# Weight products as four strips of moving columns, and earlier half stores of the last quads

## The chip, the cores and the metric

The kernel runs on the 8 cores of one Trainium2 chip, each with two of the 16 images. The metric is the device time of the slowest core in microseconds, the median of several executions.

## The reference

x is (16, 64, 64, 512) in f32. It is group-normalised (32 groups of 16 channels, over all tokens of an image) to y, and then, per image:

```
score    = softmax over tokens of y @ ch_wq            pooled = score-weighted mean of y     [512]
v        = pooled @ ch_wv + b                          [256]     (matrix 512 x 256)
z        = v @ ch_wz + b, layer norm, gamma, beta      [512]     (matrix 256 x 512)
channel  = sigmoid(z)                                  channel_out = channel * y
query    = softmax(mean(channel_out) @ sp_wq + b)      [256]     (matrix 512 x 256)
key      = sp_wv @ query                               [512]     (matrix 512 x 256, used transposed)
spatial  = sigmoid(channel_out @ key + const)          one number per token
out      = x + spatial * channel_out
```

Four products of one vector with a weight matrix (v, z, query, key) stand in each image's chain, one behind the other.

## The kernel before

Each core holds both images in on-chip memory, 32 tiles of 128 tokens x 512 channels per image, in 8 quads of 4 tiles. **Loading:** TensorE turns a quad by `turn` (one group per 128 channels, line 697) into PSUM, ScalarE copies it to a ring (line 584), VectorE takes statistics from it (`bn_stats`, line 907), and TensorE multiplies it with the score weights (`score`, line 708). **The chain of an image** is the list HOPS: `channels` (aggregate) to `groups`, `group_rs` (a power on GpSimd), the logits (line 746), the maximum, the probabilities, `weigh0` to `weigh3` (line 836: tiles weighed with probabilities, four strips of 32 output partitions side by side in the PSUM bank `wide`), `pool_cols` (transposes, line 771), then v, z, the channel weight, query, the u and w rows (broadcast over partitions into `wide` by line 722, and copied out by ScalarE, line 623), the key, its row and its bias. **Output:** for each quad TensorE turns tiles again, ScalarE scales and shifts them into the ring (line 590), `dots` (line 853) multiplies with the key in four strips, `cols` (line 862) turns the result, VectorE sums it and ScalarE makes gates; `back` (line 874) turns tiles back, and VectorE finishes them into `xs` (line 1075). Other tiles go by GpSimd (lines 562, 565) or by ScalarE and VectorE.

Every engine runs in order, and one function, `walk`, writes that order for all of them. During the chain of image 0 it puts BEHIND[0][hop] load steps of image 1 behind each hop; during the chain of image 1, BEHIND[1][hop] pieces of the output of image 0 (and, late, of image 1). A quad's output is 9 pieces, listed in PERIODS. A hop with 0 has nothing behind it: an engine that has a part in the next hop waits there.

The products v, z and key are made by `columns` (lines 713 to 717): for each block of 128 outputs and each 128 of depth, the weight block is the stationary operand and the vector's column is the moving one, 8 products of 128x128 with one column, in f32 two records each. The query (line 793) has the vector's column as stationary operand, one output partition, 256 moving columns, 4 products in sequence. VectorE adds the biases from PSUM (lines 984, 988, 1028).

The sync engine issues loads (image 0; image 1 with the channel weights behind its third and the spatial weights behind its sixth quad), and then the stores: each quad of 1 MB in one store when its four tiles are finished (lines 489 to 504), the very last quad in four stores of a tile.

## Time and profile before

| | us |
|---|---|
| runs | 182.81, 201.56, 182.44 (median 182.81) |
| the profiled execution | 182.06 |
| its span, core 1 (the slowest) | 180.3 |
| spans of the 8 cores | 177.6 to 180.3 |
| TensorE busy | 164.1 (91%) |
| VectorE busy | 115.9 (64%) |
| ScalarE busy | 96.1 (53%) |
| GpSimd busy | 55.6 (31%) |
| read, written | 18.89 MB, 16.78 MB |

Busy shares are means over unlike stages: up to some 60 us data arrives and is turned; from there to some 84 us only the chain of image 0 and the turns of image 1 run; then the chain of image 1 with output of image 0; stores run from some 114 us on.
### The profile page before, as it was taken

The numbers are of one execution on the slowest core, as the hardware profiler recorded it, in microseconds if no ns is written. First come the engines' busy times: TensorE is split into PE (matmuls) and PEld (weight loads), VectorE is DVE, ScalarE is ACT, GpSimd is POOL, SyncE is SP. The second block draws the span as 40 slices with busy tenths as digits, with TensorE's granted clock in tenths as the row PEclk, the third lists the DMA queues.
The fourth block names the chain that finished last, engine by engine and source line by source line (L and its number), as shares of the span: only waits on it lengthen the run. The fifth ranks groups of instructions, "written<-read, shape, count | busy, mean of one in ns | idle before, by whom it ended". The sixth has DMA issues, their size and how long they took to land.

```text
span 180.3 us, 3547 instructions; the slowest of 8 cores (177.6 to 180.3 us)
## 1 busy us (share of the span) xinstructions
PE 164.1 (91%) x1300; PEld 117.0 (65%) x1300; DVE 115.9 (64%) x282; ACT 96.1 (53%) x205; POOL 55.6 (31%) x60
## 2 busy tenths in 40 slices
PE   6929999889999999997699999999999999999940
PEld 6925575567534777566673289776887778887630
DVE  1063878786592766724222063849987999999990
ACT  2134777655423844652214071558898778888710
POOL 5000000011000001000692002719877939877400
PEclk9996999999999999996558996599999999999997
DMA  5999999999999400000000000505556675685787
GB/s 151 249 302 316 345 340 322 353 307 360 329 280 375 174 5 0 0 0 4 0 0 0 4 0 0 234 2 236 233 233 240 258 313 238 249 342 233 296 342 298
DMA packets 6805, 35.89 MB, mean 199 GB/s; under 512 B 771, under 2 KB 1796, under 8 KB 2820
## 3 DMA queue, kind: packets, MB, share of 16 engines
q1 hardware_dynamic: 6788, 35.67, 54.9%
q8 instruction: 10, 0.16, 0.4%
q14 instruction: 7, 0.06, 0.1%
HBM read 18.89 MB, written 16.78 MB: 198 GB/s over the span
## 4 chain that ended last, share of the span: by engine, by line
PE 83%; DMA 6%; DVE 5%; issue 1%; POOL 1%; DVEq 1%; SPq 0%; ACT 0%; ACTq 0%
PE turn L697 22%; PE back L874 10%; PE parts_ps L708 9%; PE wide L836 8%; PE small L716 6%; DMA xs<-x 6%; PE parts_ps L853 6%; PE key_ps L697 5%; PE parts_ps L862 3%; PE small L746 3%; PE small L793 2%; PE key_ps L874 2%; PE wide L722 2%; DVE xs L1075 2%; DVE channel L915 1%
## 5 line engine op out<-in xcount | busy, mean ns | idle before, releaser
L697 PE MATMUL turn<-ident,xs 128*128 128x128 f32 x348 | 55.6, 289 | 3.2 <-DMA xs<-x 3.2
L697 PEld LDWEIGHTS turn<-ident,xs 128*128 128x128 f32 x348 | 42.4, 151 | 13.0 <-ACT ring L584 5.0
L907 DVE BATCH_NORM_STATS2 bn<-ring 128x6 f32<-128x512 f32 x64 | 40.7, 682 | 13.0 <-ACT ring L584 12.8
L590 ACT ACTIVATE ring<-turn,wcol,ucol 128x384 f32<-128x384 f32 (+2 forms) x64 | 38.2, 639 | 15.1 <-PE turn L697 12.9
L584 ACT ACTIVATE ring<-turn 128x512 f32<-128x512 f32 x43 | 24.4, 599 | 24.8 <-PE turn L697 24.6
L1075 DVE SCALAR_TENSOR_TENSOR xs<-back,gate,xs 128x512 f32<-128x512 f32 x36 | 25.7, 742 | 2.9 <-PE back L874 1.4
L562 POOL TENSOR_TENSOR direct_o<-xs,rows 128x512 f32<-128x512 f32 x18 | 22.9, 1274 | 12.4 <-DVE xs L1075 12.4
L565 POOL TENSOR_TENSOR direct_o<-direct_o,rows 128x512 f32<-128x512 f32 x18 | 24.0, 1335 | 1.4
L874 PE MATMUL back<-ident,ring 128*128 128x128 f32 x144 | 22.7, 285 | 0.2 <-DVE xs L1075 0.2
L874 PEld LDWEIGHTS back<-ident,ring 128*128 128x128 f32 x144 | 17.2, 147 | 6.0 <-DVE xs L1075 4.0
L708 PE MATMUL parts_ps<-ring,score_w 128*32 128x512 f32 x128 | 17.9, 633 | 0.8 <-ACT ring L584 0.8
L538 POOL TENSOR_TENSOR rs<-group_var,halves 128x5 f32<-128x5 f32 x2 | 2.4, 1181 | 51.4 <-DVE group_var L931 51.4
L584 ACT ACTIVATE ring<-key_ps 128x512 f32<-128x512 f32 x21 | 12.6, 599 | 10.1 <-PE key_ps L697 10.0
L836 PE MATMUL wide<-xs,prob 128*32 128x512 f32 x128 | 15.3, 620 | 0.0
L1075 DVE SCALAR_TENSOR_TENSOR xs<-direct_o,gate,xs 128x512 f32<-128x512 f32 x18 | 15.3, 855 | 0.0
L697 PEld LDWEIGHTS key_ps<-ident,xs 128*128 128x128 f32 x84 | 9.4, 142 | 6.1 <-ACT ring L584 4.2
L697 PE MATMUL key_ps<-ident,xs 128*128 128x128 f32 x84 | 13.1, 279 | 0.0
L853 PE MATMUL parts_ps<-ring,key 128*32 128x384 f32 (+2 forms) x128 | 12.9, 476 | 0.0
L541 POOL TENSOR_TENSOR zrstd<-zvar,halves 128x1 f32<-128x1 f32 x2 | 1.6, 780 | 33.0 <-DVE zvar L996 33.0
L836 PEld LDWEIGHTS wide<-xs,prob 128*32 128x32 f32 x128 | 4.0, 114 | 9.1 <-issue 8.8
L648 ACT ACTIVATE ttanh<-tdot,key_bias 128x4 f32<-128x4 f32 x16 | 4.7, 296 | 9.6 <-DVE tdot L1056 9.6
L639 ACT ACTIVATE gate_parts<-parts_ps 128x384 f32<-128x384 f32 (+2 forms) x16 | 7.4, 461 | 3.8 <-PE parts_ps L853 3.5
(137 smaller groups left out, 173.0 us busy)
## 6 DMA issues: line engine op xcount, KB each, us to landing
xs<-x SPq DMA_DIRECT2D x16, 1024.0 KB, 21.2
out<-xs SPq DMA_DIRECT2D x15, 1024.0 KB, 4.1
out<-xs SPq DMA_DIRECT2D x4, 256.0 KB, 3.8
wv<-ch_wv_w SPq DMA_DIRECT2D x1, 512.0 KB, 31.3
wz<-ch_wz_w SPq DMA_DIRECT2D x1, 512.0 KB, 30.9
wq<-sp_wq_w SPq DMA_DIRECT2D x1, 512.0 KB, 18.9
wv2t<-sp_wv_w_t SPq DMA_DIRECT2D x1, 512.0 KB, 19.7
vectors<-packed SPq DMA_DIRECT2D x1, 10.0 KB, 8.2
```

What stands on the lines that cost most here:

```text
L562: nc.gpsimd.tensor_tensor(dst, xs[:, image, q * QUAD + t, :], rows[:, image, U_ROW, :], ALU.mult).then_inc(o_scaled, 1)
L565: nc.gpsimd.tensor_tensor(dst, dst, rows[:, image, W_ROW, :], ALU.add).then_inc(o_made, 1)
L584: nc.scalar.activation(ring[:, n % RING, :], turn_bank(n)[:], ACT.Copy).then_inc(kept, 1)
L590: nc.scalar.activation(ring[:, n % RING, 0:cols], turn_bank(n)[:, 0:cols], ACT.Identity, scale=ucol[:, image, j:j + 1], bias=wcol[:, image ...
L697: last = nc.tensor.transpose(turn_bank(n)[:, t * P:(t + 1) * P], xs[:, image, q * QUAD + t, j * P:(j + 1) * P], ident[:])
L708: last = nc.tensor.matmul(parts_ps[j * SW:(j + 1) * SW, :], score_w[:, q % HALF, j, :], ring[:, unit_at[image, q, j] % RING, :], start=q % ...
L716: last = nc.tensor.matmul(dst[:, o:o + 1], weight[:, i, o * P:(o + 1) * P], rhs[:, i:i + 1], start=i == 0, stop=i == depth - 1)
L836: last = nc.tensor.matmul(wide[s:s + SW, :], prob[:, t:t + 1].to_broadcast([P, SW]), xs[:, image, t, :], start=t < STRIPS, stop=t >= TILES ...
L853: last = nc.tensor.matmul(parts_ps[j * SW:(j + 1) * SW, 0:width], key[:, image, j:j + 1].to_broadcast([P, SW]), ring[:, unit_at[RUNS_IN + ...
L874: last = nc.tensor.transpose(bank_of(image, q, t)[:, j * P:(j + 1) * P], ring[:, unit_at[RUNS_IN + image, q, j] % RING, t * P:(t + 1) * P] ...
L907: v.bn_stats(bn[:, j, q, :], ring[:, n % RING, :]).then_inc(measured, 1)
L1075: v.scalar_tensor_tensor(out=xs[:, image, at, :], in0=src, scalar=gate[:, image, at:at + 1], in1=xs[:, image, at, :], op0=ALU.mult, op1=AL ...
```

## The change

v, z, key and query are made with the weight matrix as the moving operand. The vector's column, broadcast to 32 columns, is the stationary one, and four such products go side by side into the four strips of 32 partitions of one bank. ScalarE copies the 128x256 result to `partial`, two transposes turn it (hops `v_cols`, `z_cols`, `key_cols`), and VectorE sums the strips that belong together; for the query one more product with a vector of 1/32 sums the strips. Each of the four hops becomes three: part, copy, and the old one. The weighing hops become eight of four tiles. BEHIND, PERIODS and the order of the spatial weights' load are written anew; products of ones are added at two places; stores of the last three quads are split.

```
-WEIGHS = 4
+WEIGHS = 8
...
 BEHIND = (
     dict(
-        channels=2, groups=0, spread=0, group_rs=3, score=2, logits=0, row_max=1, max_all=0, max_neg=1,
-        probs=1, weigh0=1, mass=1, weigh1=0, weigh2=0, weigh3=2, weighted=5, pool_cols=0, pooled=2, v_cols=0,
-        v=4, z_cols=1, z=0, z_sum=2, z_var=1, z_rstd=1, z_beta=1, z_tanh=0, weight=2, query=0, u_row=0,
-        query_min=0, query_exp=1, u_kept=1, query_inv=0, attend=0, w_row=0, a=0, w_kept=0, key_cols=0, key=0,
-        k_row=0, const=0, key_bias=0,
+        channels=2, groups=0, spread=0, group_rs=4, score=1, logits=1, row_max=0, max_all=0, max_neg=2,
+        probs=0, weigh0=0, mass=1, weigh1=0, weigh2=0, weigh3=1, weigh4=0, weigh5=0, weigh6=0, weigh7=2,
+        weighted=5, pool_cols=1, pooled=1, v_part=0, v_copy=0, v_cols=0, v=4, z_part=0, z_copy=0, z_cols=1,
+        z=0, z_sum=1, z_var=3, z_rstd=0, z_beta=1, z_tanh=0, weight=1, query_part=0, query_copy=0, query=0,
+        u_row=1, query_min=0, query_exp=1, u_kept=1, query_inv=0, attend=0, w_row=0, a=0, w_kept=0, key_part=0,
+        key_copy=0, key_cols=0, key=0, k_row=0, const=0, key_bias=0,
     ),
     dict(
...
-        query_min=3, query_exp=9, u_kept=0, query_inv=5, attend=1, w_row=1, a=0, w_kept=7, key_cols=2, key=6,
-        k_row=4, const=0, key_bias=11,
+        channels=2, groups=2, spread=0, group_rs=1, score=2, logits=1, row_max=0, max_all=0, max_neg=0,
+        probs=2, weigh0=1, mass=0, weigh1=5, weigh2=0, weigh3=0, weigh4=0, weigh5=0, weigh6=0, weigh7=2,
+        weighted=1, pool_cols=0, pooled=2, v_part=0, v_copy=0, v_cols=0, v=2, z_part=0, z_copy=0, z_cols=0,
+        z=3, z_sum=0, z_var=1, z_rstd=1, z_beta=0, z_tanh=0, weight=2, query_part=0, query_copy=0, query=1,
+        u_row=1, query_min=3, query_exp=8, u_kept=0, query_inv=5, attend=0, w_row=2, a=2, w_kept=6, key_part=0,
+        key_copy=0, key_cols=1, key=8, k_row=1, const=0, key_bias=10,
     ),
...
-ONES_BEHIND = dict()
-
-CHANNEL_AFTER, SPATIAL_AFTER = 3, 6
+ONES_BEHIND = (dict(max_neg=2), dict(group_rs=3))
+
+ENDS = ((4,), (3, 4), (2, 4), (2, 4))
+
+CHANNEL_AFTER, SPATIAL_AFTER = 3, 4
...
-                    ends = [QUAD]
-                    if image == IMAGES - 1 and q == QUADS - 1:
-                        ends = list(range(1, QUAD + 1))
-                    for lo, hi in zip([0] + ends[:-1], ends):
+                    ends = ENDS[max(0, image * QUADS + q - (IMAGES * QUADS - len(ENDS)))]
+                    for lo, hi in zip([0, *ends[:-1]], ends):
...
+                if name in ("v_copy", "z_copy", "key_copy"):
+                    act.wait_ge(ev[name[:-4] + "part"], image + 1)
+                    at = 0 if name == "v_copy" else D
+                    nc.scalar.activation(partial[:, at:at + D], wide[:, 0:D], ACT.Copy).then_inc(ev[name], 1)
+                if name == "query_copy":
+                    act.wait_ge(ev["q_part"], image + 1)
+                    nc.scalar.activation(partial[:, 0:D], small[:, ROW_AT:ROW_AT + D], ACT.Copy
+                                         ).then_inc(ev["q_copy"], 1)
...
+            def strips(bank, products):
+
+                for s, (column, matrix) in enumerate(products):
+                    last = nc.tensor.matmul(bank[s * SW:(s + 1) * SW, 0:D], column.to_broadcast([P, SW]), matrix,
+                                            start=True, stop=True)
+                return last
+
+            def halves_of(matrix, vector):
+
+                return strips(wide, ((vector[:, h:h + 1], matrix[:, h, half * D:(half + 1) * D])
+                                     for h in range(H) for half in range(C // D)))
+
+            def turn_strips(at):
+                for c in range(D // P):
+                    last = nc.tensor.transpose(wide[:, D + c * P:D + (c + 1) * P],
+                                               partial[:, at + c * P:at + (c + 1) * P], ident[:])
                 return last
...
-                if name == "v_cols":
+                if name == "v_part":
+
                     pe.wait_ge(ev["pooled"], image + 1)
                     pe.wait_ge(weights_in, 16 * 2)
-                    columns(small[:, V_AT:V_AT + H], wv, pool_y, H, J).then_inc(ev["v_ps"], 1)
+                    strips(wide, ((pool_y[:, j:j + 1], wv[:, j, :]) for j in range(J))).then_inc(ev["v_part"], 1)
+                if name == "v_cols":
+                    pe.wait_ge(ev["v_copy"], image + 1)
+                    turn_strips(0).then_inc(ev["v_ps"], 1)
...
-                    for j in range(J):
-                        last = nc.tensor.matmul(small[0:1, ROW_AT:ROW_AT + D], ymean[:, j:j + 1], wq2[:, j, :],
-                                                start=j == 0, stop=j == J - 1)
-                    last.then_inc(ev["q_ps"], 1)
+                    strips(small[:, ROW_AT:ROW_AT + D], ((ymean[:, j:j + 1], wq2[:, j, :]) for j in range(J))
+                           ).then_inc(ev["q_part"], 1)
+                if name == "query":
+                    pe.wait_ge(ev["q_copy"], image + 1)
+                    nc.tensor.matmul(small[0:1, ROW_AT:ROW_AT + D], strip_sel[:], partial[:, 0:D], start=True,
+                                     stop=True).then_inc(ev["q_ps"], 1)
...
+                if name == "key_part":
+                    pe.wait_ge(ev["a"], image + 1)
+
+                    pe.wait_ge(ev["row"], 2 * image + 2)
+                    halves_of(wv2t, acol).then_inc(ev["key_part"], 1)
                 if name == "key_cols":
-                    pe.wait_ge(ev["a"], image + 1)
-                    columns(small[:, KEY_AT:KEY_AT + J], wv2t, acol, J, H).then_inc(ev["key_ps"], 1)
+                    pe.wait_ge(ev["key_copy"], image + 1)
+                    turn_strips(D).then_inc(ev["key_ps"], 1)
...
+                    v.tensor_reduce(small[:, V_AT:V_AT + H],
+                                    wide[:, D:].rearrange("p (h s r) -> p h s r", h=H, s=STRIPS)[:, :, :, 0],
+                                    AX.X, ALU.add).then_inc(ev["v_sum"], 1)
+                    dve.wait_ge(ev["v_sum"], image + 1)
                     v.tensor_tensor(pool_v[:], small[:, V_AT:V_AT + H], bv_col, ALU.add).then_inc(ev["v"], 1)
```

z and key have the same form with two halves of the matrix per 128 of depth. The pieces of PERIODS keep their items and stand in another order.

## Rows read from the trace of the kernel before

**Rows 1.** The page's slices: busy tenths of TensorE and its granted clock
```profile
PE   6929999889999999997699999999999999999940
...
PEclk9996999999999999996558996599999999999997
```

**Rows 2.** The page's groups: TensorE's turns, with idle time and releaser behind the bars
```profile
L697 PE MATMUL turn<-ident,xs 128*128 128x128 f32 x348 | 55.6, 289 | 3.2 <-DMA xs<-x 3.2
```

**Rows 3.** Windows: length; busy PE, PEld, DVE, ACT, POOL; PEclk, DMA share, GB/s
```profile
79.00:81.00 2.00, 2.00 (x20) 1.99 (x19) 0.16 (x1) 0.89 (x2) 0.00 (x0) 1.00 0.00 0
81.00:84.00 3.00, 2.46 (x16) 2.41 (x17) 0.53 (x6) 0.00 (x0) 0.00 (x0) 0.71 0.02 5
84.00:87.00 3.00, 2.28 (x18) 1.80 (x16) 1.96 (x13) 1.02 (x2) 0.00 (x0) 0.50 0.00 0
...
110.00:112.00 2.00, 2.00 (x11) 2.00 (x12) 0.34 (x4) 0.00 (x0) 0.64 (x1) 0.50 0.00 0
...
142.00:171.00 29.00, 28.97 (x261) 22.27 (x259) 28.25 (x56) 23.61 (x53) 20.30 (x16) 1.00 0.64 263
```

**Rows 4.** The chain of waits, image 0: start us, us, engine, tile, line, records
```profile
63.05 1.81 PE small L716 x16
...
67.81 1.68 PE small L716 x16
...
75.24 1.82 PE small L793 x8
...
79.74 1.70 PE small L716 x16
```

**Rows 5.** The chain of waits, image 1
```profile
106.55 1.95 PE small L716 x16
...
108.88 2.71 PE small L716 x16
111.59 0.74 PE turn L697 x3
...
112.98 0.95 PE back L874 x4
```

**Rows 6.** Chain: four transposes; strips of 256 columns, twice. Then ScalarE's timeline
```profile
61.74 0.44 PE wide L771 x4
...
96.99 0.43 PE parts_ps L853 x8
...
129.87 0.57 PE parts_ps L853 x8
...
97.50 0.38 ACT L639 ACTIVATE gate_parts<-parts_ps 128x256 f32<-128x256 f32 x1 [2.36 <-PE parts_ps L853]
```

**Rows 7.** Timelines of VectorE and ScalarE: start us, us, operation, shapes, idle before
```profile
62.21 0.18 DVE L959 TENSOR_REDUCE small<-wide 128x4 f32<-128x16 f32 x1 [0.85 <-PE wide L771]
62.43 0.23 DVE L964 SCALAR_TENSOR_TENSOR small<-small,inv_mass,group 128x4 f32<-128x4 f32 x1
...
81.46 0.16 DVE L1028 COPY key<-small 128x4 f32<-128x4 f32 x1 [2.10 <-PE small L716]
...
79.78 0.60 ACT L623 ACTIVATE rows<-wide 128x512 f32<-128x512 f32 x1 [0.48 <-PE wide L722]
```

**Rows 8.** The end: VectorE's timeline, and a window of the store stream
```profile
172.58 0.74 DVE L1075 SCALAR_TENSOR_TENSOR xs<-direct_o,gate,xs 128x512 f32<-128x512 f32 x1
...
174.00:179.50 5.50, 0.00 (x0) 0.00 (x0) 2.00 (x4) 0.00 (x0) 0.00 (x0) 0.85 0.97 381
```

**Rows 9.** Chain: logits of image 0 and 1, weighing at half and full clock
```profile
42.98 1.76 PE small L746 x16
...
89.36 3.38 PE small L746 x16
...
94.34 2.65 PE wide L836 x16
...
98.19 5.29 PE wide L836 x48
```

More of the change, by code:

```diff
@@ L46 @@
     (
-        "gain 0 0; back 0 0; finish 0 0; make 1 3; row_dot 1 0; make 1 2; gain 0 3; turn 2 1; back 0 1; turn 2 0",
-        "finish 0 1; row_dot 1 2; dots 1; keep 2 1; keep 2 0",
+        "make 1 3; finish 0 0; back 0 0; back 0 1; keep 2 1; turn 2 1; row_dot 1 0; turn 2 0; finish 0 1; make 1 2",
+        "gain 0 0; dots 1; keep 2 0; row_dot 1 2",
         "gain 0 2",
-        "finish 0 2",
-        "make 1 1; back 0 2; dots_keep 1; turn 2 2",
-        "row_dot 1 3; back 0 3; sums 1; turn 2 3; row_dot 1 1; keep 2 2",
-        "keep 2 3; tanhs 1",
-        "cols 1; gates 1",
-        "gain 0 1; finish 0 3",
-    ),
-    (
[9 rows of a table removed]
+        "make 1 1; finish 0 2",
+        "back 0 2; gain 0 3; turn 2 2; back 0 3; row_dot 1 1; dots_keep 1; row_dot 1 3",
+        "sums 1",
+        "keep 2 2; turn 2 3; keep 2 3; cols 1",
+        "tanhs 1; gain 0 1",
+        "gates 1; finish 0 3",
+    ),
+    (
[9 rows of a table added]
     ),
@@ L77 @@
     "v_col", "wk", "wk_ps", "wk_all", "const_ps", "key_bias", "row_ps", "row", "key_row",
+    "v_part", "v_copy", "v_sum", "z_part", "z_copy", "z_sum", "key_part", "key_copy", "key_sum", "q_part", "q_copy",
 )
@@ L280, in build @@
         wk_all = sb("wk_all", [P, IMAGES])
+        strip_sel = sb("strip_sel", [P, 1])
         junk = sb("junk", [P, C], BF16)
@@ L681, in keep_clock @@
                 for _ in range(count):
-                    nc.tensor.matmul(back_ps[1][:, 0:P], ones[:], ones[:], start=True, stop=True)
+                    nc.tensor.matmul(wide[:, 0:P], ones[:], ones[:], start=True, stop=True)
             pe.wait_ge(made, 3)
             keep_clock(ONES_FIRST)
-            pe.wait_ge(made, 13)
+            pe.wait_ge(made, 14)
             def turn(run, q, j):
@@ L711, in score @@
                 last.then_inc(scored, 1)
-            def columns(dst, weight, rhs, blocks, depth):
-                for o in range(blocks):
-                    for i in range(depth):
-                        last = nc.tensor.matmul(dst[:, o:o + 1], weight[:, i, o * P:(o + 1) * P],
-                                                rhs[:, i:i + 1], start=i == 0, stop=i == depth - 1)
+            def strips(bank, products):
[10 more added lines that the diff above has]
+                                               partial[:, at + c * P:at + (c + 1) * P], ident[:])
                 return last
@@ L726, in step @@
             def step(image, name):
-                if image == 0:
-                    keep_clock(ONES_BEHIND.get(name, 0))
+                if name in ONES_BEHIND[image]:
+                    if image:
+                        pe.wait_ge(ev["row"], 2 * image)
+                    keep_clock(ONES_BEHIND[image][name])
                 if name == "groups":
@@ L986, in step @@
                     dve.wait_ge(ev["z_ps"], image + 1)
+                    sum_halves(Z_AT).then_inc(ev["z_sum"], 1)
+                    dve.wait_ge(ev["z_sum"], image + 1)
                     dve.wait_ge(bias, 3)
```

35 lines of the change are left out of this document (21 added, 14 removed), and 18 rows, old and new, of the table PERIODS.

## The prediction

> **What bounds the kernel now.** The slices of the span come first [rows 1]: TensorE stands at nine tenths from the arrival of x to the last eighth of the span, and its granted clock is at full, past the start, except in two dips, slices 19 to 21 and around 25. The waits of the groups say why data is no matter: the turns wait 3.2 us for x, once, at the start [rows 2]. So in the middle the order of TensorE's stream is the time. The windows of time [rows 3] give the dips: 0.71 and 0.50 of the clock in 81 to 87 us (the 1.2 GHz level), 0.50 in 110 to 112; before the first fall the engine was 2.00 of 2.00 us busy, but with products of one column. In 142 to 171 us TensorE is busy 28.97 of 29 us and VectorE 28.25: two bounds side by side. The chain of waits then names the items that the change touches [rows 4, 5], all on the path that ends last. At the end the store queue is the bound: the last two quads (2 MB) leave without a gap from 174.0 to 179.5 us at 381 GB/s [rows 8].
>
> **The products, per piece.** Removed is a product of 16 records with a 128-column weight and one moving column: 1.81 us (v) and 1.68 us (z) in image 0, 1.70 us (key), 1.95 us (v, image 1), and 2.71 us (z, image 1, at half clock); and the query of 8 records one after another, 1.82 us [rows 4, 5]. Added are:
> - four strips of 256 moving columns. The same shape is in the dots, 8 records in 0.57 us at full clock [rows 6];
> - ScalarE's copy of 128x256 into `partial`: 0.38 us, starting 0.08 us after the last matmul (96.99 + 0.43 = 97.42, copy at 97.50) [rows 6]. I take the same 0.08 back to TensorE: 0.54 together;
> - two transposes: four take 0.44 us [rows 6], so 0.22;
> - VectorE's sum over strips: 0.18 us, and 0.22 from its start to the start of the operation that waits for it [rows 7].
>
> The order written out puts nothing between strips, copy and transposes (`v_part`, `v_copy` and their like are 0 in BEHIND for both images), so TensorE stands through the copy: 0.57 + 0.54 + 0.22 = 1.33 us of its stream, where its busy part would be 0.79. The query is 0.57 + 0.54 + one selecting product of 256 columns, 1.82/4 = 0.46: 1.57.
>
> **Image 0.** v 1.81 - 1.33 = 0.48 gained; z 0.35; query 0.25. The VectorE sums of v and z are covered by the load steps behind them (4 after v). The key loses: `key_part` writes `wide`, so it must wait for ScalarE's copy of the w row, 79.78 + 0.60 us plus 0.08, where the old product began at 79.74 [rows 4, 7]; 80.46 + 1.33 + 0.22 = 82.01 against 81.46, the old start of VectorE's copy [rows 7]: 0.55 lost. All of image 1's chain waits behind it on VectorE. The two added products of ones behind `max_neg` are 4 records of 0.11: 0.44 lost, as TensorE is full there. Together 0.48 + 0.35 + 0.25 - 0.55 - 0.44 = 0.1 us gained.
>
> **Image 1.** v 1.95 - 1.33 = 0.62. z 2.71 - 1.33 = 1.38, if the clock holds. It fell here during two one-column products with 0.4 us of turns between them (108.50 to 108.88) [rows 5]; the new ones stream 256 columns in four strips at once, so I take it that the dip goes. Then what ran at half behind it runs full: three turn groups of 3 records (0.74, 0.64, 0.64, one shown, against 3 x 0.11 = 0.33), two back groups of 4 (0.95, 0.85, one shown, against 0.44): 1.03 + 0.92 = 1.95. Query 0.25. Key: its wait for the w row is covered by six output pieces: 1.70 - 1.33 = 0.37. Sum 4.6 us.
>
> **The first dip.** It begins as the key's one-column products end. With strips there, the fall should come later, but behind it TensorE waits for VectorE's aggregation and GpSimd's power, then makes 16 records of 4 columns, 3.38 us at half clock against 1.76 in image 0 [rows 9]. The bounds are 0 and, if the whole dip goes, 1.62 for those, half of the 2.28 us in 84 to 87 [rows 3], and 0.89 at the weighing's start (16 records take 2.65 us there; 48 take 5.29 at full clock, so 16 take 1.76 [rows 9]): 3.7. I take 1.0, near the lower end, since the idle hole for the power remains; the three ones of image 1 (0.66 us) lie in that hole and cost nothing (1.3 if the hole were gone).
>
> **Late copies.** ScalarE is in order, and a copy of 128x512 ahead of the product's copy is 0.60 us long, like that of the w row [rows 7]. Between 0 and one such copy at each of eight places, 0 to 5 us; it is some half busy, and its copies trail the turns by one unit, so I take 0.2 each, 1.6 us lost.
>
> **Tail.** Quad 6 of image 1 was issued whole when its last tile was done at 173.3 (172.58 + 0.74), its data began at 174.0, and the stream ran on to 179.5 [rows 8]. New: half of it goes when tile 1 is done, two VectorE operations of 0.7 us earlier, at 171.9; three tiles of the quad before have then left ahead of their fourth, so the queue is free by about then. Then four halves of 1.38 us (0.524 MB at 381 GB/s) each begin 0.7 us after their issue (173.3 to 174.0 now). The last tile is done four VectorE operations of 0.67 us later, at 176.0, so the last half has its data from 176.7 to 178.1, and 0.8 us from last byte to the span's end as now: 178.9 against 180.3, gain 1.4. Bounds: nothing, and a loss of 0.7 if a half-quad's longer data is simply added behind the last tile.
>
> **The rest.** The weight loads for query and key two quads earlier delay quads 4 and 5 of image 1 by 1 MB, about 3 us at the queue's 381 GB/s [rows 8]; since the turns wait for x at the start alone [rows 2], between 0 and these 3 us; I take 0, because no later turn waited at all. GpSimd's added set-up and the finer weighing cost nothing: x comes later than the set-up. The new order of the output periods keeps the same work per quad: with TensorE at 28.97 of 29 us it has little to win; 0, between -1.5 and +1.5.
>
> **Sum.** 0.1 + 4.6 + 1.0 - 1.6 + 1.4 = 5.5 us. The profiled execution was 182.06 us (span 180.3), so 176.6. The median of the runs is 182.81, 0.75 above it; I forecast the median between, 176.9. A change of 2% (3.7 us, about what a measurement of this kernel tells from none) is reached at 179.2.
>
> **Rivals.**
> - B, the first dip goes too. For: 256-column strips and ones where one-column products stood. Against: the 4-column products and the holes for VectorE and GpSimd stay. 176.9 less the 2.7 us not yet counted is 174.2.
> - C, the second dip stays (half clock from v's copy on, the holes in the stream weigh as the one-column products did): 1.95 is not gained, z is 0.79 dearer (its busy part again): 179.6. For: half of a product's new stream is standing.
> - D, VectorE takes over: it has three more sums per image and only 0.75 us of slack in 142 to 171 [rows 3], or the new order makes a back wait for its bank. What TensorE gives back from 118 us on, and the 1.5 us bound of the order: 181.
> - E, slower. Each image gets four holes of 0.54 us and more, those of image 0 at 64 to 81 us, where the clock never fell. If it falls at z's copy, some 11 us of TensorE work until the key run at half: a turn group is 0.74 against 0.33 then [rows 5]. 176.9 + 11 = 188. It decides where more than 6 us of full-clock work falls to half. Against: four or more load steps of dense records stand between v and z. In 142 to 171 us, mostly transposes, the clock was 1.00 [rows 3].
>
> The Trainium skill, page "TensorE: Matmul & The Clock Gate", section Part 4: PE-mode transpose, speaks for E: it says a transpose does not count as busy for the clock, so putting transposes and waits where matmuls stood should lower it. The row of 142 to 171 us speaks against this rule, and it gets no more than E's chance.
>
> **Chances.** The forecast 0.48 (its own range 174.6 to 178.9), B 0.17, C 0.17, D 0.12, E 0.06. Faster by over 2%: 0.48 + 0.17 + a third of C = 0.71; slower by over 2% (186.5): 0.05; within: 0.24. The range leaves out E, the lower edge of B and part of D: 172.6 to 181.3 (B's 174.2 less the order's 1.5; D's 181).
>
> **What would show it.** Eight strip groups near 0.57 us, each copy at 0.1 to 0.3 us behind; the clock at 1.00 through v and z of image 1; `key_part` behind the w row's copy in image 0; stores' data without a gap to the end, 2.9 us after the last tile. It would be wrong by copies that start over 0.5 us late, if the windows of either dip still show 0.50 for as long, or if TensorE or VectorE stands more in the stretch of 142 to 171 us than now.

## The result: 184.9 us, 1% slower than before

The changed kernel ran in 185.12, 184.28, 184.68 and 197.81 us, median 184.9 us against 182.97 for the kernel before in the same comparison: a ratio of 1.0122, 95% interval 1.0084 to 1.016. I had forecast 176.9 us, with 172.6 to 181.3 as the range. The profiled execution took 185.12 us; its slowest core is core 5. In several executions some cores show a lower granted clock over the whole program; wherever a "mean of cores" stands below, those cores are left out, in the changed kernel and in the one run beside it on the same chip alike, and the number behind ± is the standard error.

The page of the changed kernel, its parts 1 and 2:

```profile
span 183.4 us, 3520 instructions; the slowest of 8 cores (178.8 to 183.4 us)
...
PE 159.8 (87%) x1278; PEld 107.8 (59%) x1278; DVE 118.5 (65%) x288; ACT 99.1 (54%) x213; POOL 55.3 (30%) x61
...
PE   7929999979999988985799996789969999999950
...
PEclk9985899999699999999555999999999999999995
```

Beside [rows 1], three things are to be seen. The second dip of the clock, around slice 25, is gone, as forecast. TensorE is 4.3 us less busy (164.1 before). And there is a new 6 in slice 11 of the clock, in the middle of image 0's weighing, where all eight cores had 9 before. So the work became less and the time more: the difference is standing.

The chain in the profiled executions, mean of cores, in us. "Groups" is the start of TensorE's group products, the other hops the start of their last VectorE instruction, the last tile and the end their ends. In brackets is the time since the bracketed line above. Of v, z, mean of y and the query row the time since the line above is given, and of the key the time since the query stands as a column (`a`). *p_alone* and *key_free2* are experiments told below.

```
                       before       p_alone      after        key_free2
groups, image 0        37.6         37.9         37.5         37.4
pooled, image 0        61.6 (24.0)  61.9 (24.0)  62.8 (25.3)  61.5 (24.0)
  v                          2.20         2.11         2.11         2.11
  z                          4.63         4.40         4.40         4.41
  mean of y                  5.12         4.85         4.85         4.85
  query row                  2.45         2.32         2.30         2.32
  key                        2.26         3.14         3.20         2.36
groups, image 1        84.2         84.7         85.6         83.0
pooled, image 1       105.8 (21.6) 106.8 (22.0) 107.3 (21.7) 104.8 (21.8)
query row, image 1    117.4 (11.6) 116.4 (9.6)  117.8 (10.5) 114.4 (9.6)
last tile finished    174.6 (57.2) 174.8 (58.4) 176.1 (58.3) 172.7 (58.3)
end                   179.1 (4.5)  179.3 (4.5)  180.5 (4.4)  177.6 (4.9)
```

Three stretches lose, two gain. Up to image 0's pooled vector the changed kernel takes 1.3 us more; the key of image 0 0.94 us more; from the query of image 1 to the last tile 1.1 us more. The stretch of v, z and query gains 0.7 us in image 0 and 1.1 us in image 1, where I had counted about 4.2.

### The profile page after: what moved, and what is told of

Read it like the earlier page. It is cut to its first block and busy times, and to the rows that moved or that the text cites. A ratio compares the mean times of both kernels' runs of the same rounds, so it can differ in the third digit from the quotient of the medians.

```text
span 183.4 us, 3520 instructions; the slowest of 8 cores (178.8 to 183.4 us)
## 1 busy us (share of the span) xinstructions
PE 159.8 (87%) x1278; PEld 107.8 (59%) x1278; DVE 118.5 (65%) x288; ACT 99.1 (54%) x213; POOL 55.3 (30%) x61
## 5 line engine op out<-in xcount | busy, mean ns | idle before, releaser
L710 PE MATMUL turn<-ident,xs 128*128 128x128 f32 x348 | 54.1, 287 | 3.9 <-DMA xs<-x 3.9
L710 PEld LDWEIGHTS turn<-ident,xs 128*128 128x128 f32 x348 | 41.8, 148 | 14.4 <-ACT ring L589 5.0
L915 PE MATMUL back<-ident,ring 128*128 128x128 f32 x144 | 20.8, 277 | 0.2 <-DVE xs L1130 0.2
L915 PEld LDWEIGHTS back<-ident,ring 128*128 128x128 f32 x144 | 16.1, 142 | 7.0 <-DVE xs L1130 4.0
L1130 DVE SCALAR_TENSOR_TENSOR xs<-direct_o,gate,xs 128x512 f32<-128x512 f32 x18 | 16.0, 895 | 0.0
L877 PE MATMUL wide<-xs,prob 128*32 128x512 f32 x128 | 15.9, 628 | 0.0
L710 PE MATMUL key_ps<-ident,xs 128*128 128x128 f32 x84 | 14.3, 298 | 0.0
L710 PEld LDWEIGHTS key_ps<-ident,xs 128*128 128x128 f32 x84 | 10.6, 153 | 6.1 <-ACT ring L589 4.2
L894 PE MATMUL parts_ps<-ring,key 128*32 128x384 f32 (+2 forms) x128 | 13.2, 486 | 0.0
L695 PE MATMUL wide<-ones 128*128 128x128 f32 x42 | 8.6, 384 | 1.4 <-POOL block L515 1.4
L1104 DVE CUSTOM_DVE_ANT_0 junk<-xs,key_ps,wk_all 128x512 bf16<-128x512 f32 x12 | 8.8, 737 | 0.0
```

The source lines that it names most:

```text
L710: last = nc.tensor.transpose(turn_bank(n)[:, t * P:(t + 1) * P], xs[:, image, q * QUAD + t, j * P:(j + 1) * P], ident[:])
L877: last = nc.tensor.matmul(wide[s:s + SW, :], prob[:, t:t + 1].to_broadcast([P, SW]), xs[:, image, t, :], start=t < STRIPS, stop=t >= TILES ...
L894: last = nc.tensor.matmul(parts_ps[j * SW:(j + 1) * SW, 0:width], key[:, image, j:j + 1].to_broadcast([P, SW]), ring[:, unit_at[RUNS_IN + ...
L915: last = nc.tensor.transpose(bank_of(image, q, t)[:, j * P:(j + 1) * P], ring[:, unit_at[RUNS_IN + image, q, j] % RING, t * P:(t + 1) * P] ...
L1104: v.tensor_tensor_reduce(out=junk[:], in0=xs[:, image, at, :], in1=key_row[image][:], scale=1.0, scalar=wk_all[:, image:image + 1], op0=AL ...
L1130: v.scalar_tensor_tensor(out=xs[:, image, at, :], in0=src, scalar=gate[:, image, at:at + 1], in1=xs[:, image, at, :], op0=ALU.mult, op1=AL ...
```

## The experiments

**First set: what the parts of the change cost.** *p_alone* has the products, on the old schedule:

```
-ONES_BEHIND = (dict(max_neg=2), dict(group_rs=3))
-ENDS = ((4,), (3, 4), (2, 4), (2, 4))
+ONES_BEHIND = (dict(), dict())
+ENDS = ((4,), (4,), (4,), (1, 2, 3, 4))
 (WEIGHS 4, SPATIAL_AFTER 6, PERIODS and the numbers of BEHIND as before; part and copy hops 0)
```

> The kernel before with the four strip products alone: the old BEHIND counts (0 at the new hops), old PERIODS, four weighing hops, no ones, whole stores, spatial weights behind the sixth quad. Theory 1 (the products trade TensorE's busy time for standing time in the same path: the changed kernel's v step takes 2.1 us as before, the key in image 0 is 0.9 us longer, the second dip of the clock goes and gives some 1.5 us): 0.0 to 1.5 us less than before, ratio 0.992 to 1.0. Theory 2 (the products gain what was forecast and the new order spends it): 3 to 5 us less, ratio 0.975 to 0.983. Theory 3 (the products themselves are the loss): 1 to 2.5 us more, ratio 1.006 to 1.014.

*no_products* is the changed kernel with `columns` and the old query in place of the strips, all else new:

> The changed kernel with v, z, key and query made as before (weight stationary, one moving column), all else new: order, ones, split stores, weights' load. Theory 1: the new order and the ones lose by themselves some 1.5 to 2.5 us against before, because the last stretch of output takes 1.2 us longer and image 0 up to the weighing 0.75: ratio 1.006 to 1.014. Theory 2: the same 3 us and more above before, ratio 1.016 or more. Theory 3: no slower than before, ratio 0.99 to 1.0, since the loss sits in the products.

*no_ones* is the changed kernel with `ONES_BEHIND = (dict(), dict())`; *ends_old* is it with `ENDS = ((4,), (4,), (4,), (1, 2, 3, 4))`:

> The changed kernel without the products of ones behind max_neg (image 0) and group_rs (image 1). Theory of the ones as a cost: 0.4 us less than the changed kernel where the clock holds, ratio to before 1.008 to 1.011, and the first dip as long as with them. Rival (the ones feed the clock, or shift where it falls): the dip at 46 to 50 us of image 0, seen in two of eight cores of the changed kernel, is there on more cores without them and the time is 1 us more, ratio 1.015 or more; if it is gone from all cores, the ones only moved work into it.

> The changed kernel with whole stores for the quads and four single-tile stores for the last, as before. If the split gives what was forecast (1.4 us), this is 1.4 us slower than the changed kernel, ratio to before 1.018 to 1.021. Rival (the end is held by the other cores' stores or by the last tile alone, the split gives nothing): the same as the changed kernel, ratio 1.010 to 1.014; the time from the last finished tile to the span's end stays at 4.4 us on the median core.

Measured against the kernel before: p_alone 1.0038 (1.0011 to 1.0064), no_products 1.0089 (1.0059 to 1.0119), no_ones 1.0078 (1.0044 to 1.0111), ends_old 1.0092 (1.0058 to 1.0126). Means of cores: 179.49 ± 0.14, 180.39 ± 0.13, 179.93 ± 0.13 and 180.80 ± 0.14, against 179.12 ± 0.07. So both halves lose: the products alone 0.4 us, the new schedule alone 1.3. Taking back the ones or the split stores alone brings neither 1.3 back.

**The order of the periods.** *periods_new* is p_alone with the new PERIODS alone.

> p_alone with the new PERIODS (order of the output pieces of a quad), nothing else. If the new PERIODS are the new order's loss (the stretch from the key's bias of image 1 to the last finished tile, 37.9 us before and 39.2 to 39.4 in both kernels that have them), that stretch is 39.2 us here too and the time 1 to 1.3 us above p_alone, ratio 1.009 to 1.011. Rival (the counts of BEHIND are the loss): the stretch stays at 38 us and the ratio at 1.002 to 1.006.

Mean of cores 180.37 ± 0.17 against 179.90 ± 0.13 beside it: +0.5, where p_alone has +0.4. The difference of 0.1 is inside an error of about 0.3, so on the old BEHIND the new order of the output pieces is worth no more than that either way; I had taken 0. With the new BEHIND it was not tried apart.

**Second set: the key waits for a copy.** The timeline of TensorE, changed kernel, core 1 (start, duration, line, operation, operands; in brackets the idle time before, and what ended it):

```profile
61.99 0.64 PE L729 MATMUL wide<-wv,pool_y 128*32 128x256 f32 x8
63.13 0.44 PE L740 MATMUL wide<-ident,partial 128*128 128x128 f32 x2 [0.51 <-ACT partial L625]
...
78.79 0.64 PE L729 MATMUL wide<-wv2t,acol 128*32 128x256 f32 x8 [0.78 <-ACT rows L636]
79.93 0.69 PE L740 MATMUL wide<-ident,partial 128*128 128x128 f32 x2 [0.49 <-ACT partial L625]
81.36 1.09 PE L746 MATMUL key_ps<-ident,vcol 128*128 128x128 f32 x4 [0.74 <-DVE vcol L1085]
...
128.69 0.61 PE L729 MATMUL wide<-wv2t,acol 128*32 128x256 f32 x8
130.98 0.44 PE L740 MATMUL wide<-ident,partial 128*128 128x128 f32 x2 [1.68 <-ACT partial L625]
```

The first pair is v of image 0, as drawn up: strips of 0.64, standing 0.51. The second is the key of image 0: 0.78 us of standing for ScalarE's copy of the w row, before the strips may write `wide`; then for the product's copy; then for VectorE. The third is the key of image 1, whose copy comes 1.68 us of standing later. ScalarE's timeline there shows what it had ahead:

```profile
129.33 0.71 ACT L684 ACTIVATE shift_o<-rows,gate 128x512 f32<-128x512 f32 x1
129.94 0.68 ACT L685 ACTIVATE back<-rows,gate 128x512 f32<-128x512 f32 x1
130.56 0.37 ACT L625 ACTIVATE partial<-wide 128x256 f32<-128x256 f32 x1
```

Two pieces of 0.7 us, put ahead of it by the written order. *key_free* removes both causes from p_alone: the key's strips go into the bank `small`, so they need not wait for the w row, and in image 1 the seven pieces that stood behind `w_kept` stand behind `key_copy`:

```
-                    pe.wait_ge(ev["row"], 2 * image + 2)
-                    halves_of(wv2t, acol).then_inc(ev["key_part"], 1)
+                    strips(small[:, ROW_AT:ROW_AT + D], ...the same products...).then_inc(ev["key_part"], 1)
...
                 if name == "key_cols":
+                    pe.wait_ge(ev["row"], 2 * image + 2)
                     pe.wait_ge(ev["key_copy"], image + 1)
...
-        w_kept=7, key_part=0, key_copy=0,     (image 1)
+        w_kept=0, key_part=0, key_copy=7,
```

> p_alone with two edits to the key: its strips go to the free columns of the bank small, so TensorE no longer waits for ScalarE's copy of the w row; and in image 1 the seven output pieces stand behind the key's copy instead of ahead of its strips, so the copy is not behind the gains on ScalarE. Theory 1 (the wait and the late copy are what p_alone gives back): the key step of image 0 falls from 3.14 us to about 2.4, and 0.7 to 1.5 us come off the time, ratio 0.996 to 1.001 (p_alone 1.0038). Rival (from image 1's query on VectorE sets the end, 53 to 54 of 57 us busy, and image 0's gain is lost in the phase of the clock): the key step falls as said and the time stays within 0.3 us of p_alone.

The mean of cores was 178.03 ± 0.18 against 179.90 ± 0.13. Run again as *key_free2*:

> key_free once more (p_alone with the key's strips in the bank small, and image 1's output pieces behind the key's copy), because its first runs had no undisturbed whole chip. If its undisturbed cores tell the whole (178.0 us mean against 179.9 for the kernel before), the ratio to before is 0.989 to 0.993. Rival (the slowest of eight cores is set by the phase of the clock, whatever the mean): 0.996 to 1.001.

0.993 (0.9891 to 0.997), mean of cores 177.66 ± 0.10 against 179.18 ± 0.07. *key_bank* has the other bank alone, with the pieces where they were:

> p_alone with the key's strips in the bank small, the output pieces of image 1 left ahead of its strips as in the changed kernel. It parts key_free's gain: if the wait in image 0 is the most of it (the key step 3.14 to 2.37 us and the next 0.45), 1.2 us less than p_alone, ratio 0.997; if the late copy in image 1 is (copy 1.3 us behind the strips, TensorE stands 1.7 us), 0.3 to 0.5 us less only, ratio 1.001 to 1.002.

0.9978 (0.9948 to 1.0009), 178.45 ± 0.10. So of the 1.9 us between p_alone (+0.4) and key_free2 (-1.5), 1.1 come from the bank and 0.8 from the pieces behind the copy. In the table the key step of image 0 falls from 3.14 to 2.36, and the old product took 2.26.

The 0.8 is not the copy's delay itself but a third fall of the clock. In p_alone and key_bank TensorE stands 1.9 to 2.0 us for the copy of image 1's key. On two of p_alone's eight cores and on five of key_bank's the clock is at half for 3.4 us right behind it; on no core counted here of key_free, key_free2, key_ends or filled, which have the pieces behind the copy. Windows of p_alone, core 5, where it fell, and core 0, where it did not (its copy comes 3.5 us earlier):

```profile
130.00:132.00 2.00, 0.32 (x8) 0.00 (x0) 1.54 (x5) 2.00 (x5) 1.92 (x2) 1.00 0.93 385
132.00:134.00 2.00, 1.77 (x14) 1.78 (x15) 1.82 (x9) 1.26 (x4) 1.39 (x2) 0.88 0.34 139
134.00:136.00 2.00, 2.00 (x11) 2.00 (x10) 1.50 (x5) 1.60 (x4) 1.17 (x1) 0.50 0.27 115
```

```profile
130.00:132.00 2.00, 2.00 (x19) 1.49 (x21) 1.66 (x5) 1.97 (x6) 1.11 (x2) 1.00 0.00 0
```

From the query row to the key's bias of image 1 a core of p_alone takes 20.2 us without the fall and 21.8 with it, a core of key_free2 20.5. So moving the pieces costs 0.3 us on a core whose clock holds and saves 1.3 on one whose clock would fall; for key_bank's eight cores that comes to 0.7, near the 0.8. The changed kernel stands 1.68 us there, and the clock held on all eight cores.

**Third set: fill the other holes.** *filled* is key_free with one load step or output piece moved from behind the next hop to behind each copy of v, z and query (`v_copy=1, z_copy=1, query_copy=1` in both images, one fewer after each); *filled_ends* adds the split stores.

> key_free with one load step (image 0) or output piece (image 1) behind the copies of v, z and query, taken from the hops right behind them, so that TensorE works while ScalarE copies. Theory 1 (standing time is the price of the products): the steps of v, z and query in image 0 get shorter in TensorE's stream by about 0.5 us each, 1.5 us by the end of image 0, and the time falls by 1 to 1.5 us against key_free, ratio 0.988 to 0.994. Rival (the last stretch takes it back): image 0's chain ends 1 us earlier or more and the last tile is finished no more than 0.4 us earlier, ratio 0.996 to 1.001.

> filled with the split stores of the changed kernel. By the forecast of the tail 1.4 us less than filled (ratio 0.0077 lower); by what the changed kernel showed against ends_old (0.9 us at most, inside the intervals) 0.2 to 0.9 us less, ratio 0.001 to 0.005 lower.

179.78 ± 0.16 and 179.67 ± 0.15, against 178.03 ± 0.18 for key_free on the same chip: 1.7 us worse. TensorE's timeline of filled, core 1:

```profile
67.19 0.44 PE L739 MATMUL wide<-ident,partial 128*128 128x128 f32 x2
68.44 0.38 PE L820 MATMUL small<-zsq,ones 128*128 128x1 f32 x2 [0.81 <-DVE zsq L1045]
...
76.40 0.60 PE L852 MATMUL small<-ainv,qrow 1*128 1x1 f32 x4 [0.75 <-DVE ainv L1075]
77.26 0.62 PE L745 MATMUL wide<-ident,wcol 128*128 128x128 f32 x4 [0.26 <-ACT rows L635]
```

The transposes of z now start with no standing before them, and the 0.81 us is behind them. From pooled to key the chain took 18.8 us, in key_free 18.15; from the key to its bias 2.23 against 1.78; z of image 1 2.33 against 2.04. The load steps are a fixed stock; a step that fills one hole is missing in another, and the chain waits for the filler: v of image 0 takes 3.1 us where key_free takes 2.1.

**The split stores by themselves.** *key_ends* is key_free2 with the new ENDS.

> key_free with the split stores. Theory (the split gives 0.2 to 0.9 us, as the ends_old pair shows: 180.8 against 180.4 us per core): ratio 0.001 to 0.005 below key_free2. Rival (a smaller tail is taken back where two cores of a pair store together): within 0.001 of key_free2.

0.9947 (0.9917 to 0.9977), mean of cores 177.53 ± 0.11 against 177.66 ± 0.10: 0.1 us. With ends_old against the changed kernel (180.80 ± 0.14 and 180.43 ± 0.24, on different chips) the gain is 0.1 to 0.4, not the 1.4 forecast. Windows of 174 to 179 us of the changed kernel, cores 0, 1 and 6 (as in [rows 3]; the last three columns are clock, DMA share and GB/s):

```profile
174.00:179.00 5.00, 0.00 (x0) 0.00 (x0) 1.74 (x3) 0.00 (x0) 0.00 (x0) 0.60 1.03 297
...
174.00:179.00 5.00, 0.00 (x0) 0.00 (x0) 1.73 (x3) 0.00 (x0) 0.00 (x0) 0.64 0.91 303
...
174.00:179.00 5.00, 0.17 (x2) 0.00 (x0) 2.86 (x5) 0.10 (x1) 0.00 (x0) 0.80 0.97 387
```

Core 0's DMA engines are all busy and move 297 GB/s; those of core 6 move 387 with no more of their time. Cores 0 to 3 end within 0.5 us of each other (180.5 to 181.0), core 6 outlasts cores 4 and 7 (180.1 against 178.8). It looks as if cores that store at the same time share a path, which no experiment here took apart. My 381 GB/s was read on the core that ended last of all.

**The best key with the new schedule.** *after_key* is the changed kernel with key_free's two edits.

> The changed kernel with key_free's two edits alone. If the key's two waits are that much of the changed kernel's loss, 1.5 to 1.9 us come off it: ratio to before 1.001 to 1.004 against its 1.0122. Rival (the new order and the ones keep the end where it is): above 1.008.

1.0108 (1.006 to 1.0156), 180.17 ± 0.20 against 179.18 ± 0.07. The key's gain in image 0 is there; its last tile is done at 176.10 us, as in the changed kernel (176.08). From the query row of image 1 to the last tile it takes 58.9 us, the changed kernel 58.3: the two edits cost 0.6 there, and the changed kernel had no fall of the clock at this place that they could have spared. From the key's bias to the last tile alone it is 39.4 and 39.2, no_products 39.4, and the kernels on the old schedule 37.95; but the new BEHIND has one piece fewer done by then, so part of that is only where the line is drawn.

**Fourth set: is VectorE the bound behind the query?** *before_light* is the kernel before, and *p_light* is p_alone, with the key's dot on VectorE cut to 32 of 512 columns:

```
-in0=xs[:, image, at, :], in1=key_row[image][:]
+in0=xs[:, image, at, 0:32], in1=key_row[image][:, 0:32]
```

> The kernel before with every row_dot of VectorE cut from 512 to 32 columns (those gates are then of a part of the dot): 18 operations of 0.74 us become some 0.15, VectorE's work from image 1's query to the last tile 53.0 to about 44 us, no other engine's changes. If VectorE bounds that stretch, it falls from 57.2 us to 55 or less (TensorE is 53.9 busy there) and the ratio is 0.985 or lower. Rival (TensorE alone bounds it): 57 us and a ratio of 0.998 to 1.0.

> p_alone with the same cut of the row_dots. If VectorE holds back what the products give before the query, the last stretch (58.3 us in p_alone) falls to that of before_light or below, and this is 1.5 to 3 us faster than before_light. Rival (the products' own waits lengthen the stretch, whatever VectorE has to do): it stays 0.8 to 1.2 us longer than in before_light, and the time is within 0.5 us of before_light.

From the query row to the last tile: before 57.21 us, before_light 56.85 (four cores); p_alone 58.44, p_light 57.30 (two cores). VectorE's busy time in it is 53.0, 48.3, 54.1, 48.0. The window of 142 to 171 us, before_light, core 5:

```profile
142.00:171.00 29.00, 28.96 (x259) 22.21 (x258) 24.73 (x55) 23.57 (x51) 20.09 (x16) 1.00 0.66 268
```

Against [rows 3] VectorE has 3.5 us of slack more and TensorE is at 28.96 as before: with the old products TensorE bounds this stretch alone, and VectorE close behind it costs 0.4 us. With the strips the stretch is 1.23 us longer in the mean, but that has two cores in it whose clock fell at the key, and p_light's two cores had no such fall. The six cores of p_alone whose clock held take 58.04: 0.83 more than before. With VectorE light 0.45 of that stays (57.30 against 56.85), so some 0.4 hangs on VectorE's load, and the fall makes up the other 0.4 of the mean. By the hops, the 0.83 lie between the query and the key's bias, 0.40 up to the key and 0.43 from there (5.41 against 4.98); behind the bias both take 37.95.

**Fifth set: products of ones against the dips.** *before_ones* is the kernel before with four products of ones between v and z of image 1, where the clock fell.

> The kernel before with four products of ones (0.86 us of TensorE at full clock) between v and z of image 1, the products as they were. If streaming columns keep the clock there, the second dip (4.7 us at half clock a core) goes, and the stretch from pooled vector to query, 11.6 us, gets 1.0 to 1.5 us shorter: ratio 0.994 to 0.999. Rival (the dip costs nothing because that stretch waits for its chain): the stretch is 0 to 0.9 us longer, ratio 1.0 to 1.005.

Mean of cores 181.10 ± 0.21 against 179.06 ± 0.15: 2 us slower. The second dip stayed: 6.8 us at 1.2 GHz on each of the four cores counted, where the kernel before had 6.8 on three cores and 3.4 on five (mean 4.7). The stretch from pooled to query is 13.25 us; of the cores before it took 12.4 with the long dip and 11.1 with the short one, so the ones cost their 0.8 us and held nothing. A few dense records beside the one-column products did not keep the clock; taking the one-column products away did (p_alone and every kernel with strips: no time at 1.2 GHz there).

For the first dip there is a place where TensorE stands and nothing else is ready: behind the key of image 0 and around the groups of image 1. *ones_in_holes* is key_free with

```
-ONES_BEHIND = (dict(), dict())
+ONES_BEHIND = (dict(k_row=3), dict(groups=3, group_rs=5, max_neg=2))
-                    nc.tensor.matmul(wide[:, 0:P], ones[:], ones[:], start=True, stop=True)
+                    nc.tensor.matmul(bank[:, 0:P], ones[:], ones[:], start=True, stop=True)
```

with `bank` `back_ps[1]` in image 0 and `wide` in image 1. *ones_in_holes2* is the same kernel again, and *before_holes* is the kernel before with the same ones.

> key_free with ones where TensorE stands between the key of image 0 and the weighing of image 1: three ahead of the key's row, three ahead of the groups, five behind them while GpSimd makes its power, two behind the maximum. If the first dip (13.2 to 14.6 us at half clock a core) can be closed, the 16 records of four columns fall from 3.4 to 1.8 us and the way from groups to weighing from 8.8 to 7 us or less: 2 to 3.5 us below key_free2, ratio 0.974 to 0.982. Rival (the one-column products and the 4-column ones let it fall all the same): the dip stays, only later or shorter, and the ones cost up to 0.5 us: ratio 0.990 to 0.996.

> ones_in_holes once more, since its first runs had two undisturbed whole chips only. If its undisturbed cores tell (174.9 us mean against 179.1 for the kernel before), the ratio is 0.974 to 0.981. Rival (one core of eight keeps the dip and sets the time): 0.985 to 0.993.

> The kernel before with the same ones in the same holes (three ahead of the key's row in image 0; three ahead of the groups, five behind them, two behind the maximum in image 1) and its products as they were. If the ones close the dip by themselves, 2.5 us less than before, ratio 0.984 to 0.989. Rival (the one-column key product of image 0 lets the clock fall ahead of the ones, as it does now, and the ones then run at half): the dip stays and the ratio is 0.997 to 1.003; then the gain of ones_in_holes belongs to both together.

ones_in_holes: 0.9783 (0.946 to 1.0105), 174.90 ± 0.20 against 179.06 ± 0.15. ones_in_holes2: **0.9768 (0.9708 to 0.9828)**, median 179.05 us against 182.32, lowest 176.86; 175.18 ± 0.25 against 179.20 ± 0.09. before_holes: 0.9955 (0.9921 to 0.9989), 178.01 ± 0.14. Windows of key_free2 (core 7), then of ones_in_holes2 (core 1), 81 to 96 us:

```profile
81.00:84.00 3.00, 1.81 (x19) 1.54 (x19) 1.64 (x10) 1.02 (x2) 0.00 (x0) 0.71 0.02 5
84.00:87.00 3.00, 1.64 (x8) 1.24 (x7) 0.87 (x7) 1.23 (x4) 2.41 (x2) 0.50 0.00 0
87.00:90.00 3.00, 3.00 (x16) 3.00 (x15) 0.00 (x0) 0.07 (x1) 2.88 (x3) 0.50 0.00 0
90.00:93.00 3.00, 2.71 (x15) 1.49 (x18) 1.15 (x4) 1.29 (x4) 2.92 (x3) 0.50 0.00 0
```

```profile
81.00:84.00 3.00, 2.33 (x21) 2.19 (x21) 0.60 (x6) 0.45 (x2) 0.00 (x0) 1.00 0.03 5
84.00:87.00 3.00, 2.49 (x28) 2.26 (x27) 2.09 (x13) 1.02 (x2) 0.11 (x1) 1.00 0.00 0
87.00:90.00 3.00, 2.30 (x21) 2.06 (x20) 0.39 (x3) 1.30 (x4) 2.92 (x3) 1.00 0.00 0
90.00:93.00 3.00, 2.72 (x16) 2.45 (x15) 1.14 (x4) 0.41 (x3) 2.92 (x3) 0.63 0.00 0
```

The clock stays at full through 90 us, where it had been at half from 82 on. What that does to the logits of image 1, the timelines of the same two show:

```profile
86.70 3.55 PE L772 MATMUL small<-score_rs,parts 128*128 128x4 f32 x16
```

```profile
86.38 1.28 PE L694 MATMUL wide<-ones 128*128 128x128 f32 x10
...
88.83 1.93 PE L772 MATMUL small<-score_rs,parts 128*128 128x4 f32 x16
```

The same 16 records in 1.93 us instead of 3.55. Per core the first dip holds 14.6 us at 1.2 GHz before, 14.6 in the changed kernel, 13.2 in key_free2, 6.4 in before_holes, 3.8 in ones_in_holes2. From groups to pooled of image 1 it takes 21.6 us before, 21.8 in key_free2, 19.5 in ones_in_holes2: 2.3 of the 2.5 us between the last two. With the old products the same ones give 1.2 us, the strips with the free key give 1.5 without them, and both together 4.0: in before_holes the second dip is 6.8 us on all eight cores and the stretch from pooled to query 12.5 us instead of 11.6. This kernel, the strips with a key that no longer waits for the w row, the old schedule, and ones where TensorE would stand, beats both kernels, by 2.3% over the one before (1.7 to 2.9%).

## Why the prediction was wrong, step by step

**Image 1's products, 4.6 us forecast: the step that failed.** "In the middle the order of TensorE's stream is the time": I counted what TensorE no longer does, less the copies, as gained. Up to the query I had 4.2 of the 4.6; measured, 1.1 (11.6 to 10.5). Windows of the changed kernel, core 1, to be read beside the 0.50 of 110 to 112 us in [rows 3]:

```profile
108.00:110.00 2.00, 1.30 (x13) 0.69 (x13) 0.92 (x4) 0.79 (x3) 0.00 (x0) 1.00 0.01 4
110.00:112.00 2.00, 1.23 (x13) 0.89 (x10) 1.40 (x10) 1.40 (x3) 1.26 (x1) 1.00 0.00 0
112.00:114.00 2.00, 2.00 (x20) 1.74 (x24) 1.62 (x4) 1.02 (x4) 1.49 (x2) 1.00 0.07 25
114.00:116.00 2.00, 1.21 (x16) 0.16 (x8) 1.72 (x5) 1.02 (x3) 1.92 (x2) 1.00 1.02 418
```

The clock part was right: 1.00, the dip gone. TensorE is busy 7.3 us from pooled to query against 11.4, so 4.1 less. But it stands 3.2 us where it stood 0.2, and of these only the 1.6 of three copies were in the forecast. The timelines of GpSimd and VectorE show in whose hands the chain is after the z product:

```profile
112.51 1.01 POOL L546 TENSOR_TENSOR zrstd<-zvar,halves 128x1 f32<-128x1 f32 x1 [1.17 <-DVE zvar L1049]
```

```profile
112.36 0.75 DVE L1130 SCALAR_TENSOR_TENSOR xs<-direct_o,gate,xs 128x512 f32<-128x512 f32 x1
113.21 1.41 DVE L1130 SCALAR_TENSOR_TENSOR xs<-back,gate,xs 128x512 f32<-128x512 f32 x2
114.53 0.21 DVE L1054 SCALAR_TENSOR_TENSOR zbet<-zgam,zrstd,small 128x4 f32<-128x4 f32 x1
```

The power is done at 113.52 and used at 114.53, behind tiles that the order puts ahead of it on VectorE; `ymean` follows at 115.18, and until then TensorE has stood 0.79 us. What TensorE saves ahead of such a hand-over is gained only as far as the hand-over is ready. p_alone, with the old places of the pieces, stands 2.5 us and gains 2.0 in this stretch, so the new places cost 0.9.

Two more parts of the 4.2 were never there. The dip was priced on core 1, which had 6.8 us at half clock in this stretch and took 12.4; two other cores were like it, and five had 3.4 and took 11.1. Counted on core 1 the gain is 2.0, and 2.8 in p_alone. And a product's path from its first strip to its last transpose is 0.64 + 0.51 + 0.44 = 1.59 us, not 1.33, with the 0.22 of VectorE's sum behind it in the chain for v and z. Rival D had the mechanism, an engine behind TensorE that becomes the bound, but I had put it only behind 118 us.

**Image 0's products.** v, z and query 0.48 + 0.35 + 0.25 forecast; the steps v, z, mean of y and query give 0.09 + 0.23 + 0.27 + 0.15 = 0.74. Each product gave less than forecast. One part is the path of 1.59 us where I had 1.33; the other is the sums of v and z, 0.22 each, which lie in the chain, where I had called them covered. The key: 0.55 lost forecast, 0.94 measured. The wait for the w row is as described: TensorE stands 0.78 for it, and p_alone without it (key_free2) is 0.78 shorter. The product itself I had at 0.15 gained with its sum; without the wait it is 0.1 longer than the old one (2.36 against 2.26).

**Late copies, 1.6 us lost: right in sum, wrong in place.** With the unavoidable 0.54 at each of the eight products my sum was 5.9 us of standing; core 1 shows 0.51, 0.51, 0.50, 0.49 in image 0 and 0.81, 0.51, 0.50, 1.68 in image 1, together 5.5. One of them, the key of image 1, has most of what is avoidable. The agreement is luck: I had spread 0.2 over all eight.

**The ones and the finer weighing, 0.44 lost: measured 1.3.** Up to pooled of image 0 the step is 25.3 us against 24.0 in the mean. By cores it has three parts. The new order of the hops, which I had at nothing, costs 0.5 (no_ones, on the five cores whose clock held: 24.5), 0.3 of it in the weighing itself (9.41 against 9.09). The ones cost what I gave them, 0.44 (the changed kernel, on its six such cores: 24.9). And on two cores, core 5 of them, the clock fell in it, which it never did before, and they take 26.5:

```profile
44.00:47.00 3.00, 3.00 (x27) 2.87 (x26) 1.46 (x5) 0.61 (x2) 0.00 (x0) 0.93 0.95 289
47.00:50.00 3.00, 3.00 (x17) 2.44 (x19) 1.48 (x3) 1.68 (x5) 0.00 (x0) 0.50 0.98 294
50.00:53.00 3.00, 2.69 (x24) 1.18 (x16) 0.97 (x3) 0.36 (x1) 0.00 (x0) 1.00 1.00 349
```

17 records in 3.00 us at 0.50, directly behind the logits' 16 records of 4 columns, though TensorE is busy throughout. It costs such a core 1.6 us, 0.4 in the mean, and the time is that of the slowest core: core 5 ends at 183.4, the others at 178.8 to 181.0. The profiled executions show the fall on some cores of every kernel with the new BEHIND (the changed kernel 2, no_ones 3, no_products 1, ends_old 4, after_key 2), and on no core of the kernel before and of the fourteen other runs, which keep its order up to there; so it comes with the new order, and neither the ones nor the products are needed for it. Which part of the order, the steps moved from behind `max_all` and `probs` or the late first weighing, was not tried. The forecast had looked for such a fall (rival E) at z's copy in 64 to 81 us; the clock held there.

**The first dip, 1.0 gained: measured 0.** 14.6 us at 1.2 GHz in both kernels, and the steps from groups to weighing of image 1 equal to 0.05 us. The strips alone shorten it on one core of eight (key_free2, 13.2). The reason that I gave for the lower bound, the idle holes, is the one that decides: with ones in them 3.8 us are left, with the old products 6.4.

**Tail, 1.4: measured 0.1 to 0.4.** The last tile was late by everything before it, and the stores of several cores at once run below the 381 GB/s of one.

**Query to last tile, 0.4 gained at the key and 0 behind it counted: 1.1 lost.** The strips alone lose 0.8 here where the clock holds (p_alone), about half of it through VectorE's load; the new order alone loses 0.7 (no_products, 57.94 against 57.21). Together they lose 1.1. What in the new order does it is open.

The Trainium skill, page "TensorE: Matmul & The Clock Gate", section Part 4: PE-mode transpose, was weighed in the prediction: it says that a transpose does not count as busy for the clock in the same way. In the changed kernel the windows above, 108 to 116 us, with fewer matmul records, more transposes and more standing than before, hold 1.00. By that rule the clock should have fallen there; the trace does not agree.

## What to carry to other kernels

Work taken off the busiest engine is gained only as far as the next item of the chain is ready: before counting it, follow the chain through the other in-order engines and ask what the written order has put ahead of the hand-over. A result that must pass through a copy wants a bank that nobody else holds. Filler ahead of the copy lets TensorE stand for it, and here the price was a fall of the clock on some cores more than the wait itself. So read every core of a profile: a dip of the clock differed in length from core to core, and a price taken from one core was not the mean. And a hole in TensorE's stream ahead of a long run of small products can be worth filling with products of ones, which cost nothing where the engine would stand (key to bias of image 0: 1.72 us with them, 1.74 without), and their full time where it would not.

## What the hardware showed that was not expected

- The falls of the clock came behind products with a 128x128 weight and one to four columns, or behind standing. Behind four-column products it fell with TensorE busy 3.00 of 3.00 us (changed kernel, core 5, 47 us); it held at 1.00 with TensorE busy 1.2 to 1.3 of 2 us between strips of 256 columns and transposes.
- Behind 1.9 to 2.0 us of standing between such strips and their transposes it fell on two of eight cores (p_alone) and on five of eight (key_bank), 1.6 us a core; behind 1.68 us in the changed kernel on none.
- 26 records of ones in four places, 4.0 us of TensorE's time (0.83 + 0.83 + 1.28 + 1.06 in ones_in_holes2, core 1), took 9.4 us off the time at 1.2 GHz with the strips (13.2 to 3.8). With the old products they took 8.2 off the first dip (14.6 to 6.4), and left the second (6.8 against 4.7).
- The eight-record strips with 256 columns took 0.64 us for a matrix of 512x256, the same product with one column 1.7 to 1.95 at full clock; the copy behind the strips takes 0.37 to 0.38, and TensorE stands 0.49 to 0.51 for it where nothing is ahead of it.
- At the end the DMA engines of one core moved 387 GB/s and those of another 297 at the same busy share, when its neighbours stored too.
